# Layer 1's attention heads in pairs, in row and column groups of TensorE, with the first half of their inputs made ready beside the last expert

### What does this kernel compute?

```python
def _L1_xattn_ref(x, latents, mask, ...):       # x: context (77 rows), latents: the tokens
    xn = layernorm(x, ln_x_g, ln_x_b)
    ln = layernorm(latents, ln_l_g, ln_l_b)
    q = ln @ Wq.T
    kv = jnp.concatenate([xn @ Wkv.T, ln @ Wlkv.T], axis=1)
    k, v = (kv[..., :INNER], kv[..., INNER:])
    q, k, v = (split_heads(q), split_heads(k), split_heads(v))   # 4 heads of 64
    qn = rmsnorm(q, qn_g) * SCALE
    kn = rmsnorm(k, kn_g)
    attn = jnp.einsum('bhid,bhjd->bhij', qn, kn)                 # 1024 x (77 + 1024)
    attn = jnp.where(full_mask[:, None, None, :], attn, -jnp.finfo(attn.dtype).max)
    attn = jax.nn.softmax(attn, axis=-1)
    out = jnp.einsum('bhij,bhjd->bhid', attn, v)
    return out.transpose(0, 2, 1, 3).reshape(b, m, INNER) @ Wo.T + bo

x = x + jnp.tanh(g_xattn[1]) * _L1_xattn_ref(ctx_768, _layernorm(x), mask, ...)
```

### What does the change do?

The schedule puts layer 1's tokens, keys and first two queries of a chunk ten to six slots earlier, the first chunk beside the second chunk's last expert, and spaces pairs of heads one slot apart. `pair1` replaces `head1`: two heads of a tile are computed at once, their scores alternately in rows 0 to 63 and 64 to 127 of the array, into two PSUM tensors of two banks each (the banks that the experts use otherwise), and their values alternately in columns 0 to 63 and 64 to 127. Maximum, exponential and scaling work on 1024 columns in one instruction; the 77 context columns are handled apart and in place. The probabilities lie in the experts' H buffers and the turned ones in the P ring. The schedule of the product keys and of the experts' down projections is not altered by the diff.

```diff
-        weights("a1", at - 4, at)
-        weights("a1k", at - 4, at)
-        ctx1 = small(Job("context1", 4, b=b), at + 2)
-        s = at + 2
+        weights("a1", at - 10, at - 6)
+        weights("a1k", at - 10, at - 6)
+        ctx1 = small(Job("context1", 4, b=b), at - 8)
+        tiles = list(range(b * TPB, (b + 1) * TPB))
         for i, c in enumerate(chunks_of(b)):
-            s = tokens(2, c, at + 2 + 3 * i, ("llg", "llb"), True)
-        s = max(s, ctx1)
-        for i in range(TPB):
-            e = small(Job("keys1", 3, tile=b * TPB + i, b=b), s + i)
-        s, e = s + 1, e
-        for i in range(TPB):
-            t = b * TPB + i
-            q = s + 5 * i
-            small(Job("query1", 4, tile=t, b=b), q + 2)
-            h0 = max(e, q + 6)
-            for h in range(4):
-                end = small(Job("head1", 4, tile=t, h=h, b=b), h0 + (h * 5) // 4)
-            end = small(Job("out1", 2, tile=t, b=b), end)
-            s = h0 - 6 - 5 * i
+            s = max(ctx1, tokens(2, c, at - 6 + 8 * i, ("llg", "llb"), True))
+            for k, t in enumerate(tiles_of(c)):
+                e = small(Job("keys1", 3, tile=t, b=b), s + k)
+            if i == 0:
+                for k in range(2):
+                    small(Job("query1", 4, tile=tiles[k], b=b), s + 4 + k)
+        for i, t in enumerate(tiles):
+            at0 = e + 2 * i
+            if i > 1:
+                small(Job("query1", 4, tile=t, b=b), at0 - 5)
+            for h in range(2):
+                job = Job("pair1", 5, tile=t, h=h, b=b)
+                put(at0 + h, 0.2, job, 0)
+                put(at0 + h, 0.4, job, 1)
+                put(at0 + h + 1, 0.1, job, 2)
+                put(at0 + h + 1, 0.3, job, 3)
+                put(at0 + h + 1, 0.5, job, 4)
+            end = small(Job("out1", 2, tile=t, b=b), at0 + 2)
...
+        def h_buffer(name):
+
+            hi, lo, raw, at = split_buffer(name, CTOK)
+            return hi, lo, raw, sb(f"{name}_whole", [P, 2 * CTOK], F32, at)
...
-        h_ring = Ring([split_buffer(f"H{i}", CTOK)[0:3] for i in range(4)])
+        h_ring = Ring([h_buffer(f"H{i}") for i in range(4)])
...
-        banks = [ctx.enter_context(nc.psum_tensor(f"bank{i}", [P, BANK], F32)) for i in range(8)]
+        wide = [ctx.enter_context(nc.psum_tensor(f"wide{i}", [P, 2 * BANK], F32)) for i in range(2)]
+        banks = ([w[:, i * BANK:(i + 1) * BANK] for w in wide for i in range(2)]
+                 + [ctx.enter_context(nc.psum_tensor(f"bank{i}", [P, BANK], F32)) for i in range(4, 8)])
         up_ring, small_banks, ops_ring = Ring(banks[0:2]), Ring(banks[4:7]), Ring(banks[7:8])
         acc = banks[2:4]
...
-        def plan_head1(j, p):
...
+        def plan_pair1(j, p):
...
+                j.up = [up_ring.take() for _ in range(2)]
+                j.wide_free = [j.up[0].free + j.up[1].free, acc_free[0] + acc_free[1]]
...
+            elif p == 1:
+                j.pb, j.exp, j.ctx_exp, j.normal = [], [], [], []
+                for _ in range(2):
+                    j.pb.append(h_ring.take())
...
+                for u in j.up:
+                    u.until(j.exp[0])
...
-                elif kind == "head1":
-                    h, r, i = j.h, 64 * (j.h % 2), j.h // 2
+                elif kind == "pair1":
+                    c = j.h
                     if p == 0:
                         e.wait_ge(*j.q.qT_at)
                         e.wait_ge(*j.k1)
+                        for r in range(2):
+                            for t in j.wide_free[r]:
+                                e.wait_ge(*t)
                         for n in range(2):
-                            wait_free(j.ps[n])
-                            m = e.matmul(j.ps[n].it[:, :], j.q.qT.it[r:r + 64, i * P:(i + 1) * P],
-                                         KT1[r:r + 64, i, n * 512:(n + 1) * 512], start=True, stop=True)
-                            m.then_inc(j.scored[n][0], 1)
+                            for r in range(2):
+                                m = e.matmul(wide[r][:, n * BANK:(n + 1) * BANK], j.q.qT.it[64 * r:64 * r + 64, c * P:(c + 1) * P],
+                                             KT1[64 * r:64 * r + 64, c, n * 512:(n + 1) * 512], start=True, stop=True)
+                                if n == 1:
+                                    m.then_inc(j.scored[r][0], 1)
                     elif p == 2:
-                        e.wait_ge(*j.normal)
-                        for n in range(3):
-                            wait_free(j.ps4[n])
-                            kp = P if n < 2 else KC
-                            for a in range(4 if n < 2 else 1):
-                                c0 = n * 512 + a * P
-                                m = turn(j.ps4[n].it[0:kp, a * P:(a + 1) * P], j.pb.it[:, c0:c0 + kp])
-                            m.then_inc(j.p_turned[n][0], 1)
+                        e.wait_ge(*j.normal[0])
+                        e.wait_ge(*j.normal[1])
+                        wait_free(j.ps4[0])
+                        for r in range(2):
+                            h = 2 * c + r
+                            m = turn(j.ps4[0].it[0:KC, r * P:(r + 1) * P], j.q.sc.it[:, h * KC:(h + 1) * KC])
+                        m.then_inc(j.p_turned[0][0], 1)
+                        for r in range(2):
+                            wait_free(j.ps4[1 + r])
+                            for a in range(4):
+                                m = turn(j.ps4[1 + r].it[:, a * P:(a + 1) * P], j.pb[r].it[3][:, a * P:(a + 1) * P])
+                            m.then_inc(j.p_turned[1 + r][0], 1)
                     elif p == 3:
-                        if h == 0:
+                        for r in range(2):
+                            wait_free(j.ps4[3 + r])
+                            for a in range(4):
+                                m = turn(j.ps4[3 + r].it[:, a * P:(a + 1) * P], j.pb[r].it[3][:, 512 + a * P:512 + (a + 1) * P])
+                            m.then_inc(j.p_turned[3 + r][0], 1)
+                    elif p == 4:
+                        if c == 0:
                             wait_free(j.q.ops)
-                        for n in range(3):
-                            e.wait_ge(*j.pT_at[n])
-                            kp = P if n < 2 else KC
-                            for a in range(4 if n < 2 else 1):
-                                blk = 4 * n + a
-                                m = e.matmul(j.q.ops.it[r:r + 64, i * P:(i + 1) * P], V1[0:kp, blk, h * 64:(h + 1) * 64],
-                                             j.pT[n].it[0:kp, a * P:(a + 1) * P], start=blk == 0 and h < 2, stop=blk == TPB,
-                                             skip_group_check=True)
-                            m.then_inc(j.pv[n][0], 1)
+                        for i in (0, 1, 2):
+                            e.wait_ge(*j.pT_at[i])
+                        for blk in (TPB,) + tuple(range(TPB)):
+                            if blk == 4:
+                                e.wait_ge(*j.pT_at[3])
+                                e.wait_ge(*j.pT_at[4])
+                            kp = P if blk < TPB else KC
+                            for r in range(2):
+                                src = j.pT[0].it[0:KC, r * P:(r + 1) * P] if blk == TPB else j.pT[1 + r].it[:, blk * P:(blk + 1) * P]
+                                m = e.matmul(j.q.ops.it[64 * r:64 * r + 64, c * P:(c + 1) * P],
+                                             V1[0:kp, blk, (2 * c + r) * 64:(2 * c + r + 1) * 64], src, start=blk == TPB and c == 0,
+                                             stop=blk == TPB - 1, skip_group_check=True)
+                        m.then_inc(j.pv[0], 1)
...
-                elif kind == "head1":
-                    if p == 0:
-                        e.wait_ge(*j.top)
-                        wait_free(j.pb)
-                        for n in range(2):
-                            e.activation(j.pb.it[:, n * 512:(n + 1) * 512], j.ps[n].it[:, :], ACT.Exp, bias=j.tn.it[:, 3:4],
-                                         accum_out=j.tn.it[:, 4 + n:5 + n]).then_inc(j.exp[n][0], 1)
-                        e.wait_ge(*j.q.sc_at)
-                        e.activation(j.pb.it[:, S:S + KC], j.q.sc.it[:, j.h * KC:(j.h + 1) * KC], ACT.Exp, bias=j.tn.it[:, 3:4],
-                                     accum_out=j.tn.it[:, 6:7]).then_inc(j.exp[2][0], 1)
+                elif kind == "pair1":
+                    if p == 1:
+                        for r in range(2):
+                            e.wait_ge(*j.top[r])
+                            wait_free(j.pb[r])
+                            bias, h = j.tn.it[:, 3 + 8 * r:4 + 8 * r], 2 * j.h + r
+                            e.activation(j.pb[r].it[3][:, :], wide[r][:, :], ACT.Exp, bias=bias,
+                                         accum_out=j.tn.it[:, 4 + 8 * r:5 + 8 * r]).then_inc(j.exp[r][0], 1)
+                            ctx_part = j.q.sc.it[:, h * KC:(h + 1) * KC]
```

(125 more changed lines are left out.)

### What does the profiler show before the change?

How to read it: one execution, slowest core, us unless ns; L and a number is a source line. 1 busy time by engine, 2 the same in 40 slices (tenths; PEclk the granted TensorE clock), 3 DMA queues, 4 the chain that set the end, 5 groups by cost and what they waited for, 6 DMA issues and landing times.

```text
span 3434.9 us, 43876 instructions
## 1 busy us (share of the span) xinstructions
PE 3044.5 (89%) x16312; PEld 2498.9 (73%) x16312; DVE 1968.7 (57%) x4557; ACT 1346.4 (39%) x2358; POOL 186.2 (5%) x230
## 2 busy tenths in 40 slices
PE   5899997888777799999996987877899999989999
PEld 4798996565655688888884665655678787869998
DVE  5545445555555487777545555655578787444443
ACT  2475554333122243333443333032333333535554
POOL 1100000100013000000001000012000000000000
PEclk9799998888776999999997888767999999979999
DMA  2001111000100100100110000000101001001111
GB/s 79 19 32 44 50 44 42 1 1 1 35 7 22 61 32 31 44 25 31 44 42 1 1 1 16 25 6 24 62 31 44 25 31 43 19 31 50 50 50 38
DMA packets 33806, 105.83 MB, mean 31 GB/s; under 512 B 4220, under 2 KB 8931, under 8 KB 33213
## 3 DMA queue, kind: packets, MB, share of 16 engines
q1 hardware_dynamic: 33597, 103.02, 8.9%
HBM read 100.91 MB, written 2.10 MB: 30 GB/s over the span
## 4 chain that ended last, share of the span: by engine, by line
PE 68%; DVE 21%; ACT 5%; issue 4%; POOL 1%; DMA 0%; SPq 0%; DVEq 0%; ACTq 0%; POOLq 0%
PE bank L1034 14%; PE bank L1035 13%; PE bank L1036 13%; PE bank L1420 7%; PE bank L1049 6%; PE bank L1332 3%; PE bank L1352 3%; DVE P L2310 2%; PE bank L1505 2%; DVE MASK L2311 2%; DVE P L1801 1%; PE bank L1246 1%; DVE MASK L2317 1%; DVE P L2319 1%; PE bank L1385 1%
## 5 line engine op out<-in xcount | busy, mean ns | idle before, releaser
L1733 ACT ACTIVATE H_raw<-bank,cols 128x512 f32<-128x512 f32 x544 | 373.9, 689 | 809.9 <-PE bank L1036 809.2
L1420 PE MATMUL bank<-W_raw,H_raw 128*128 128x256 f32 x2176 | 523.7, 384 | 23.6 <-DVE X L2181 21.8
L1034 PE MATMUL bank<-XT_hi,W_hi 128*128 128x512 f32 x1088 | 479.0, 440 | 6.4 <-DVE W_lo L1930 2.9
L1420 PEld LDWEIGHTS bank<-W_raw,H_raw 128*128 128x128 f32 x2176 | 414.6, 192 | 92.1 <-issue 28.3
L1035 PE MATMUL bank<-XT_lo,W_hi 128*128 128x512 f32 x1088 | 431.5, 397 | 0.0
L1036 PE MATMUL bank<-XT_hi,W_lo 128*128 128x512 f32 x1088 | 429.2, 394 | 0.0
L1049 PE MATMUL bank<-ident,P 128*128 128x128 f32 (+1 forms) x1360 | 236.8, 326 | 169.3 <-DVE P L1801 101.9
L2174 DVE TENSOR_TENSOR H_lo<-H_raw,H_hi 128x512 fp32r<-128x512 f32 x272 | 187.9, 692 | 275.4 <-ACT H_hi L1736 273.9
L1049 PEld LDWEIGHTS bank<-ident,P 128*128 128x128 f32 (+1 forms) x1360 | 189.0, 172 | 212.7 <-DVE P L1801 111.7
L1034 PE MATMUL bank<-W_hi,H_hi 128*128 128x256 f32 x1088 | 308.4, 283 | 1.3 <-DVE X L2181 1.1
L1036 PE MATMUL bank<-W_hi,H_lo 128*128 128x256 f32 x1088 | 308.3, 283 | 0.0
(11 more groups left out here) (268 smaller groups left out, 5227.1 us busy)
## 6 DMA issues: line engine op xcount, KB each, us to landing
W_raw<-in_blocks SPq DMA_DIRECT2D x136, 512.0 KB, 3.3
V_raw<-in_blocks SPq DMA_DIRECT2D x37, 512.0 KB, 3.9
X<-in_x SPq DMA_DIRECT2D x4, 512.0 KB, 7.0
V_whole<-in_up_embed SPq DMA_DIRECT2D x2, 1024.0 KB, 5.5
out<-X SPq DMA_DIRECT2D x4, 512.0 KB, 2.9
P<-in_ctxw SPq DMA_DIRECT2D x5, 256.0 KB, 4.1
rows<-in_rows SPq DMA_DIRECT2D x1, 1024.0 KB, 5.1
P<-in_ctxw SPq DMA_DIRECT2D x5, 128.0 KB, 4.6
```

Of the source, the lines that this page charges most:

```text
L1034: e.matmul(out, lh, rh, start=first, stop=False, skip_group_check=True)
L1420: m = e.matmul(out, raw[:, i * P:(i + 1) * P], j.wd[f // 4].hold.it[2][:, f % 4 * D:(f % 4 + 1) * D], start=f == 0 and i % 2 == 0, stop=f ...
L1733: e.activation(raw[:, :], j.ups[p].it[:, :], ACT.Gelu, bias=bias).then_inc(j.gelu[p][0], 1)
```

### How fast was the old version?

| | |
|---|---|
| time, median of 3 | 3441.84 us |
| profiled execution: own time, span | 3436.95 us, 3434.9 us |
| mean granted TensorE clock | 0.906 |
| TensorE matmul busy | 3044.5 us (89%) |
| VectorE busy | 1968.7 us (57%) |
| ScalarE busy | 1346.4 us (39%) |
| chain that ended last: PE, DVE, ACT | 68%, 21%, 5% |
| scores (L1332), matmul busy | 154.5 us, 256 instructions of 64x512, mean 744 ns |
| exponentials (L1694), ScalarE | 86.8 us, 128 instructions of 128x512, mean 683 ns |
| turns (L1049), matmul busy | 236.8 us, 1360 instructions |

### Faster or slower?

Change in run time: -4.4%.

The kernel takes 3289.61 us (median of 4 runs, 3284.63 to 3295.15) against 3440.71 us before on the same chip: ratio 0.9562, 95% interval 0.9547 to 0.9577. That is 151 us less; 3306 us was predicted.

What follows compares the result with a forecast made beforehand. Around the change TensorE does only layer 1, so its stages were counted in full, with a pair's serial chain setting the heads' pace. 3442 - 100 (heads in pairs) - 36 (early start) = 3306 us, range 3240 to 3375 us.

Steps and rivals of the forecast that it cites:

- the 100 that it took: Layer 1's heads: 8 us less on 16 tiles, 130 us, of which 100 was taken because of a lower clock.
- Scores and values fall by about 2 us a head: Layer 1's heads: two heads' matmuls in different groups run side by side, 64 heads, 130 us less TensorE work.
- The groups carry the gain; if they do not overlap, waits hold TensorE at half clock, a pair takes over 17 us and the kernel ends at 3460 us: Counter-case in the heads: some 10 us a batch more, with colliding starts 3460 us; slower was given 0.05.
- A pair takes 11 to 13 us, all its steps one after the other: Layer 1's heads: a pair's serial chain with hand-overs near 11 us, about 24 to 25 us a tile.
- The tile it was compared with: Heads before the change: 262 and 265 us for eight tiles of four heads, 32.9 us a tile.
- A TensorE that waits more will be granted less clock than 0.85: Layer 1's heads: more waiting lowers TensorE's clock, so 100 of the 130 us is taken.
- The early start hides half of the stage ahead of the heads, 36 us in all: Last expert to first scores, 570 to 618 us: starting beside the last expert hides 18 us a batch.

### Why was the prediction right, and where its reasons were wrong?

**The main cause.** Working on two heads as a pair shortened layer 1's heads from 248.5 and 246.4 us to 165.8 us in each sequence, 163 us. An earlier start of the layer's inputs, part of the same change, cost time: with it taken back and the pairs kept, the kernel took 3267.17 us, 171 less than the kernel before, and with it 3289.61 us, so that 151 us remain (from 3440.71 us). A little under a third of what the heads gained is the overlap of matmuls in different parts of the array. The rest came with the pairs' schedule and wider instructions: TensorE waits less, runs less of the time at half clock, and needs less time of its own in longer strings of matmuls. This division is shown by a run that kept every instruction's size, buffer and wait but put both heads into the same rows and, but for the context block, the same columns of the array (odd heads not computed): it took 3338.55 us, 49 us more than the changed kernel, and 100 us less than the kernel before.

**The forecast of the time** (3306 us, 3240 to 3375) held, and that it came so near is partly luck: the heads gained 63 us more than the 100 that it took, and the early start came out 58 us worse than its 36, two errors that nearly cancel.

- *"Scores and values fall by about 2 us a head" if the groups overlap:* right for the scores and less for the values. Eight score instructions, two heads', take 1.97 us with the overlap and 3.63 us without. The TensorE busy time of a sequence's heads fell from 185 to 136 us by the overlap, 49 us, which is 1.5 us a head; but the heads fell by 25 us only, from 191.0 to 165.8, as VectorE's maxima then came back into the chain. The Trainium skill says in TensorEngine Tiling (Array Packing), Key Properties, that different tiles of the array can load weights and multiply at the same time; the trace agrees, for fp32 and 64 rows, with 1.97 us against 3.63.
- *The groups carry the gain; if they do not overlap, waits hold TensorE at half clock, a pair takes over 17 us and the kernel ends at 3460 us:* this is the step whose mechanism failed. Pairs without any overlap took 11.9 us each and brought the heads from 248.5 to 191.0 us in a sequence, 57.5 less. Before, TensorE was idle for 24.2 of 248.5 us and ran at a mean clock of 0.86; with pairs in one part of the array it was idle for 6.0 of 191.0 us at 0.94. The idle time accounts for 18 us. A mean clock of 0.86 is half speed in 28% of the stretch, about 70 us and so 35 us lost; at 0.94 it is 23 us and 11 us lost: that accounts for another 24 us. Some 15 us are left, and they are about what TensorE's longer strings save: one head's 18 value instructions took 2.11 us and a pair's 36 take 3.86, four score instructions took 1.97 and eight take 3.63, four turns took 0.60 and eight take 1.02. By these rows, an estimate, a pair saves 1.0 us and a sequence's 16 pairs 16 us. The prediction had counted the pair's longer serial chain as a cost, and not that TensorE now has the preceding pair's turns and values to run beside a pair's softmax.
- *A pair takes 11 to 13 us, all its steps one after the other:* it takes 165.8 / 16 = 10.4 us. The two maxima with their small reductions take 2.9 us where 3.3 were counted, and the exponential (1.7 counted) and the sums and scaling (1.6) are not on the chain, where TensorE's values, output and query work and turns stand instead. The tile it was compared with was 2 us too long, too: 32.9 us came from stretches that reach past the last values, and the heads themselves took 31.1 and 30.8 us a tile. (The exponential over 512 columns is 683 ns on the page before, not 0.69 us; nothing hangs on it.)
- *"A TensorE that waits more will be granted less clock than 0.85":* wrong in direction. TensorE's busy share fell from 90% to 82% and the granted clock rose from 0.86 to 0.92. In the kernel before the waits of a tile stand together: TensorE was busy for 3.3 of the 5.5 us from 718.0 and then, though it was busy without a break, ran at 1.2 GHz from 723.8 to 730.4 us, where four score instructions took 3.48 us instead of 1.97; this came back in every tile. With pairs it waits 1.4 us once a pair, and the clock fell in a few of the tiles only. So the mean busy share did not tell the clock. That the grouping of the idle time did is a reading of these traces; no run varied it alone. Together, 163 us were measured on the heads where 130 were worked out and 100 taken.
- *The early start hides half of the stage ahead of the heads, 36 us in all:* wrong in sign. Taking it back made the kernel 22 us faster (3267.17 us, ratio 0.9510, interval 0.9486 to 0.9534, against 0.9547 to 0.9577 with it). In the first sequence the stage behind the last expert did shrink, from 50.6 to 32.0 us, but the first scores stood at 617.6 us against 618.2: the first chunk's work moved into the last expert, whose last addition slipped from 567.6 to 585.6 us. There TensorE waited 3.7 us for VectorE's normalisation of these tokens, was busy for 6.0 of the 10 us from 560, and had a clock of 0.66. With the old start the first scores came at 623.7 us, so that 6 us were saved there and not 18. In the second sequence the schedule places this work two slots behind the last expert (the diff's offset counts from the end of the product keys, which come later), so nothing was hidden. The diff puts the first chunk's tokens eight slots earlier and the second chunk's only three, so that eight slots lie between them where it had been three: the second chunk's were turned 28.7 us behind the first's, against 13.75 us with the old placing, and the first scores came 71.7 us after the last addition instead of 62.8. With the old start in the second sequence alone that distance was 65.0 us and the kernel took 3284.0 us, too near 3289.6 for a verdict.

**What stays open.** Most of what the early start costs is not explained. From the end of the first sequence's heads to the last expert's last addition in the second, beside product keys and experts where the diff changes no line, the kernel before took 950.3 us, the changed kernel 960.4, the kernel with pairs and the old start in both sequences 942.3, and the kernel with the old start in the second sequence alone 960.4 again. The layer's length in slots differs by seven, an odd number, between the two placings, and the schedule ranks expert phases by even and odd slots; whether that is the reason wasn't tried. Nor is it settled why the last expert of the first sequence still ended at 583.7 us when the turns of the first chunk's tokens were placed three slots later; TensorE was then busy for 11.4 of the 14 us from 570, where it had been busy throughout. And no run separates, within the pairs, the new order of the steps from the instructions over 1024 columns: the busy time of VectorE in the heads fell by 2 us and that of ScalarE by 11 from the kernel before to the pairs in one part of the array.

### What carries over to other kernels?

Where one engine alternates between short dependent steps, take two items a step and put the preceding pair's turns and products between this pair's scores and the use of its softmax: some 113 of the 163 us on the heads came with that and the wider instructions, without packing the array. When an overlap is to be tested by taking it away, change the part of the array and not the order of the instructions. Before starting a stage's inputs beside the stage ahead, check in the slots that something is running there, that TensorE does not wait for them in the middle of that stage, and that the last input's chain does not start later than it could.

### What did the runs show of the hardware that was not expected?

In these traces (fp32) TensorE starts matmuls of different row or column groups out of program order. With the first head's four score instructions ahead of the second head's four, all eight still ran two at a time and took 1.93 to 2.0 us, as with the heads alternating, and 3.63 us only when both heads used the same rows. With the values of the first half in blocks of ten instructions a head, the second head's first matmul started after seven of the first head's ten (2 on the context and 5 on the tokens), and 16 value instructions of the second half took 1.55 us against 1.09 us when the heads alternate. Weight loads and matmuls both passed those of another group. The Trainium skill says in TensorE: Matmul & The Clock Gate, Part 3, The mechanism, that matmuls are strictly first in, first out, with only weight loads pulled ahead; here the measurement differs, and it decides. Alternating by hand still paid in the trace of the values, but not in the time of the kernel (3284.27 and 3289.61 us).
